# Transposing the quantised row tiles of the second batch by DMA in a fused quantised product and 3-bit feed-forward kernel

### Which function is being tuned?

```python
def fake_quant(x, scale, zp):
    q = jnp.clip(jnp.round(x / s + z), 0.0, 255.0)
    return (q - z) * s

def _L0_xattn_ref(x1, x2, x1_scale, x1_zp, x2_scale, x2_zp):
    q1 = fake_quant(x1, x1_scale, x1_zp)
    q2 = fake_quant(x2, x2_scale, x2_zp)
    return jnp.matmul(q1, q2)

def _L0_ffn_ref(x, weight_q3, weight_norm, bias):
    w = _block_dequantize_3bit(weight_q3, weight_norm).reshape(OUT_FEATURES, IN_FEATURES)
    return jnp.einsum('bsi,oi->bso', x, w) + bias

x = x + _L0_xattn_ref(_layernorm(x, axis=-1), ctx_4096, ...)     # ctx_4096: (2, 2048, 2048)
x = x + _L0_ffn_ref(_layernorm(x, axis=-1), ...)
```

### What was edited?

For the row tiles of the second batch, TensorE's transposes and ScalarE's copies are left out. ScalarE's instruction stream issues one transposing DMA per tile from `rows` to `u1T`, 128 x 2048 float16. It waits until the tile is in `rows` and, beyond the first, until the transfer of the tile before has landed. VectorE waits for the transfer two tiles back before it writes a slot of `rows` anew. In stage 4 TensorE waits for the transfers instead of the evictions.

```diff
             def transposed_x(pair, slot, b):
                 m = pair * 2 + slot
+                if m >= RT:
+                    act.wait_ge(u1_ready, m + 1)
+                    if m > RT:
+                        act.wait_ge(u1T_moved, 16 * (m - RT))
+                    act.dma_start(u1T_rows(b, m - RT * b, None).rearrange("p (t m) -> p t m", m=P),
+                                  rows[:, slot], transpose=True).then_inc(u1T_moved, 16)
+                    return
                 for a in range(2):
                     act.wait_ge(u1T_done, m * 2 + (a + 1))
                     act.activation(u1T_rows(b, m - RT * b, a), tp[a][:, :], ACT.Copy).then_inc(u1T_ready, 1)
...
                 elif y == 0:
-                    act.wait_ge(u1T_done, 2 * NT)
+                    act.wait_ge(u1T_moved, 16 * RT)
...
             def take_x(pair, slot):
                 m = pair * 2 + slot
                 dve.wait_ge(x_rounded, m + 1)
-                if not (isinstance(m, int) and m < 2):
+                if m >= RT + 2:
+                    dve.wait_ge(u1T_moved, 16 * (m - RT - 1))
+                elif m >= 2:
                     dve.wait_ge(u1T_done, m * 2 - 2)
                 TS(rows[:, slot], x_q, 255.0, c1, ALU.min, ALU.subtract).then_inc(u1_ready, 1)
...
             def product1(h, i, s, j):
                 b = s // NC
                 if s % NC == 0:
-                    pe.wait_ge(u1T_ready, (j * I + (RT * b + i + 1)) * 2)
+                    if b == 0:
+                        pe.wait_ge(u1T_ready, (j * I + (i + 1)) * 2)
+                    else:
+                        pe.wait_ge(u1T_moved, (j * I + (i + 1)) * 16)
...
                         if s == WPREP - 1 and j == 1 and i == I - 1:
                             pe.wait_ge(shift_ready, WPREP)
-                            pe.wait_ge(u1T_ready, 2 * NT)
+                            pe.wait_ge(u1T_ready, 2 * RT)
                             pe.wait_ge(rowsum_ready, 1)
                             transpose_weights(0)
                         product1(h, i, s, j)
-                        if s in (1, 2) and i < 2:
-                            transpose_x(h + 2, i)
```

More of the change, by code:

```diff
@@ L161, in build @@
         u1T_ready = sem("u1T_ready")
+        u1T_moved = sem("u1T_moved")
         rowsum_done = sem("rowsum_done")
```

### Where does the old version spend its time?

One profiled execution on the slowest core, in us unless ns is written; L12 is line 12 of the kernel. 1 busy time (PEld: TensorE's weight loads), 2 busy tenths in 40 slices (PEclk: granted clock), 3 DMA queues, 4 the chain that ended last, 5 costly groups with the idle time before them and its releaser, 6 DMA issues.

```text
span 1049.3 us, 12697 instructions
## 1 busy us (share of the span) xinstructions
PE 969.6 (92%) x4856; PEld 444.3 (42%) x4856; DVE 612.1 (58%) x961; ACT 328.3 (31%) x150; POOL 1.6 (0%) x10
## 2 busy tenths in 40 slices
PE   1899999999886295999999999999999999999998
PEld 0454444444332142544444444444444444444443
DVE  6868756667679557879377762652743735624111
ACT  4777653323644312213333303303213123030000
POOL 0000000000000000000000000000000000000000
PEclk9899999999988697999999999999999999999999
DMA  8899877898555642121355533424525334324110
GB/s 320 311 358 354 301 235 255 287 320 295 201 100 116 113 103 70 48 73 40 121 141 132 139 73 117 123 46 134 128 52 140 76 104 120 77 67 95 52 48 30
DMA packets 131460, 155.17 MB, mean 148 GB/s; under 512 B 76000, under 2 KB 78048, under 8 KB 127200
## 3 DMA queue, kind: packets, MB, share of 16 engines
q1 hardware_dynamic: 50208, 102.26, 31.6%
q10 hardware_dynamic: 81216, 52.43, 18.8%
HBM read 104.34 MB, written 33.55 MB: 131 GB/s over the span
## 4 chain that ended last, share of the span: by engine, by line
PE 79%; DVE 7%; issue 5%; ACT 4%; DMA 4%; ACTq 0%; SPq 0%; DVEq 0%
PE acc L1011 20%; PE acc L1012 20%; PE acc L1013 20%; PE acc L981 15%; ACT full L420 2%; PE acc L986 1%; DMA yT<-full 1%; DVE full L664 1%; ACT full L363 1%; DVE W L712 1%; DVE bn_x L566 1%; DMA x_scratch<-resid 1%; DMA W<-in_x 1%; ACT full L371 1%; PE psC L966 1%
## 5 line engine op out<-in xcount | busy, mean ns | idle before, releaser
L1011 PE MATMUL acc<-W,yT 128*128 128x512 f16 (+1 forms) x1024 | 388.3, 379 | 0.0
L1012 PE MATMUL acc<-W,yT 128*128 128x512 f16 (+1 forms) x1024 | 388.1, 379 | 0.0
L1013 PE MATMUL acc<-W,yT 128*128 128x512 f16 (+1 forms) x1024 | 388.1, 379 | 0.0
L981 PE MATMUL acc<-W 128*128 128x512 f16 x1024 | 237.6, 387 | 9.0 <-DVE resid L629 8.7
L888 DVE SCALAR_TENSOR_TENSOR resid<-acc,drv,resid 128x512 f32<-128x512 f32 x64 | 48.1, 751 | 259.1 <-PE acc L1013 257.6
L981 PEld LDWEIGHTS acc<-W 128*128 (+1 forms) x1024 | 99.2, 99 | 131.7 <-issue 26.3
L1013 PEld LDWEIGHTS acc<-W,yT 128*128 128x128 f16 x1024 | 100.2, 98 | 120.9 <-issue 0.3
L1011 PEld LDWEIGHTS acc<-W,yT 128*128 128x128 f16 x1024 | 100.3, 98 | 120.5
L1012 PEld LDWEIGHTS acc<-W,yT 128*128 128x128 f16 x1024 | 100.2, 98 | 120.5
L420 ACT ACTIVATE rows<-scratch,small 128x2048 f16<-128x2048 f32 x6 | 57.1, 9512 | 162.5 <-DMA yT<-rows 162.5
L420 ACT ACTIVATE rows<-full,small 128x2048 f16<-128x2048 f32 x6 | 57.0, 9505 | 154.9 <-DMA yT<-rows 140.0
(11 more groups left out here) (100 smaller groups left out, 538.6 us busy)
## 6 DMA issues: line engine op xcount, KB each, us to landing
yT<-in_ctx ACTq DMA_DIRECT2D x26, 1024.0 KB, 7.6
resid<-in_x SPq DMA_DIRECT2D x64, 256.0 KB, 5.6
x_scratch<-resid SPq DMA_DIRECT2D x64, 256.0 KB, 4.9
resid<-x_scratch SPq DMA_DIRECT2D x64, 256.0 KB, 4.0
out<-resid SPq DMA_DIRECT2D x64, 256.0 KB, 2.4
W<-in_x SPq DMA_DIRECT2D x8, 1024.0 KB, 9.5
W<-in_x ACTq DMA_DIRECT2D x8, 1024.0 KB, 7.4
yT<-in_ctx SPq DMA_DIRECT2D x6, 1024.0 KB, 13.5
```

The lines of the kernel that those rows point to most:

```text
L981: nc.tensor.matmul(acc[i][:, :], u1T_rows(s // NC, r, None)[:, t * P:(t + 1) * P], u2[:, s % 2, t, :], start=(t == 0), stop=False)
L1011: nc.tensor.matmul(acc[bank][:, :], yh, wh, start=(t == 0), stop=False)
L1012: nc.tensor.matmul(acc[bank][:, :], yh, wl, start=False, stop=False)
L1013: last = nc.tensor.matmul(acc[bank][:, :], yl, wh, start=False, stop=(t == T - 1))
```

### What were the times without the change?

| | |
|---|---|
| median of 3 runs | 1051.96 us (1050.12 to 1052.04) |
| profiled execution | 1051.16 us, its span 1049.3 us, granted TensorE clock 0.974 |
| busy: TensorE / VectorE / ScalarE | 969.6 us (92%) / 612.1 us (58%) / 328.3 us (31%) |
| the chain that ended last | PE 79%, DVE 7%, issue 5%, ACT 4%, DMA 4% |
| transposes of the 16 row tiles, bank tpA | 128 of them, the median of one 219 ns |
| their evictions from tpA by ScalarE | 16, the median of one 1024 ns |

### What happened to the run time?

New time over old: 1.0331, so slower.

The kernel after took 1086.26 us (median of 4 runs, 1085.11 to 1090.59) against 1052.0 us before (1050.12 to 1052.26): a ratio of 1.0331, 95% interval 1.0304 to 1.0358. It is slower by 34 us, where 1055 us and a range up to 1069 us had been forecast.

A forecast was written before the change was run, and what follows sets the result against it. The prediction took TensorE as the limit in stages 1 and 2: 7.2 us saved there, used up by ScalarE's waits, 3.1 us and 0.1 us beyond the slack, so +3 us on 1052.0 us: 1055 us, range 1043 to 1069 us.

The forecast's parts named there:

- The gain: Stages 1 and 2: eight tiles of 0.90 us leave TensorE, 7.2 us; kept whole, 1044.8 us.
- The mechanism: Stages 1 and 2: ScalarE waits for a pair's first transposed tile to land before issuing the second, delaying the next context rounding.
- The sum: Whole kernel: the savings of stages 1 and 2 used up by waits, +3 us in all, 1055 us.
- wait terms: ScalarE's waits: 6.5 us in stage 1 and 3.5 us in stage 2, beyond the slack 3.1 and 0.1 us.
- one slack of 3.4 us: Stage 1: the next context block was ready 3.4 us ahead of TensorE's start on it; stage 2 was assumed the same.
- The 3.4 us for a transpose with nothing ahead of it: Stages 1 and 2: estimated landing time of one transpose, half the 6.7 us of the later ones twice as large.
- contention could cost more: Stages 1 and 2: transposes contending with the loads could cost more than the forecast carried; no size given.

### Why was the prediction wrong?

**The main cause.** The kernel became 34 us slower because transposing by DMA costs far more than moving the bytes, and ScalarE and VectorE wait for it. Before, stages 1 and 2 lasted 77 us with TensorE always busy and the DMA engines busy 0.87 of the time. After, ScalarE's stream was held for 5.11 us as a median by the issue of each transpose, a pair's first tile landed only 12.73 to 18.90 us after its issue, and ScalarE came to the next stage's context so late that TensorE waited 16.22 us and 10.89 us for it. With plain copies of the same 0.5 MB tiles in the transposes' place, and the same waits, the ratio to the kernel before was 1.0061, with transposes 1.0331: the transposing itself is 28 us. A copy was issued in 0.51 us as a median, and a pair's first landed after 7.9 to 11.1 us. No other way to issue the transposes helped much: from SyncE's queue the ratio was 1.0248, with the first tile ahead of the context load 1.0252, without ScalarE's wait for the landing 1.0248 (of two runs).

**The gain: right.** Eight tiles at 0.90 us were to leave TensorE, 7.2 us. With the transposes left out altogether, stages 1 and 2 were 3.55 and 3.57 us shorter, and the ratio was 0.9938 (0.9908 to 0.9968), 6.5 us.

**The mechanism: half right.** The prediction said that ScalarE would stand still until a pair's first tile had landed, and that the next context block would be late for TensorE. It is so: four landings of 14.42, 18.90, 13.23 and 12.73 us lie on the chain of waits. The prediction had nothing for the issue's hold on ScalarE, nor for VectorE, which waited 24.7 us until the transposes had read the slots of `rows`; TensorE waited 8.2 us for VectorE's sums in turn.

**The sum: wrong in its wait terms.** It was +3 us, from a wait 3.1 us beyond the slack in stage 1 and 0.1 us beyond it in stage 2, with the 7.2 us used up. First, it counted one wait for each stage, set against one slack of 3.4 us, though each stage has two half-steps with a wait in each. Second, the waits were too short. For the tile behind an x load and a context load it had 13 us, and that tile took 18.90 us. For stage 2 it had 3.5 us, because no x load is in the queue there; but a context load is issued 0.5 us ahead of the first tile there too, and the landings took 13.23 and 12.73 us. The 3.4 us for a transpose with nothing ahead of it came closer: the second tiles of the pairs landed after 4.3 to 5.3 us. So stage 2 was to begin 3.1 us later than before and began 22.4 us later (139.19 against 116.77 us). Third, no term stood for the time that a transpose takes from its issuer and from the DMA engines, and "contention could cost more" put no number on it.

Both could have been read in the kernel before, from a quiet window in which one transpose of 1 MB is the only traffic. First the window (us, busy time of the engines, then granted clock, DMA share and GB/s), then the issue (start us, busy us):

```profile
746.00:753.00 7.00, 7.00 (x34) 3.21 (x33) 6.47 (x24) 0.00 (x0) 0.00 (x0) 1.00 0.80 150
```

```profile
746.69 4.72 ACTq L428 DMA_TRANSPOSE yT<-rows  x1
```

0.80 of 7 us is 5.6 us of packet time, so an estimate for half the size is 2.8 us, and half of 4.72 us, 2.4 us, of the issuer's stream. Eight times 2.8 us is 22.4 us, with 10 us free in the two stages: a loss of some 12 us was to be feared, if nothing could move into other stages.

**What of it is DMA time.** The queues' packets took 528.8 us of all 16 engines' time before and 567.3 us after, 38.4 us more; with plain copies they took 12.9 us more. Adding these to the 67.0 us of packet time in the two stages (0.87 x 77) gives 105 us for the transposes and 80 us for the copies; the two stages lasted 111 us and 82 us. But the sum is arithmetic and not the cause shown. With eight such transposes added to the kernel before, from SyncE's queue and read by nobody, it gives 67.0 + 29.4 = 96 us, and the stages lasted 83.9 us. So a shortage of the DMA engines' time doesn't by itself account for 34 us; that ScalarE and VectorE wait for the transfers is part of it.

**Where the 41 us of loss go.** From the kernel without the transposes (0.9938) to the kernel after (1.0331) is 0.0393, or 41 us. Plain copies with all waits account for 13 us of it; the transposing for the other 28 us. Split another way: issued from SyncE's queue the transposes lose 1.0248 - 0.9938 = 0.0310, 33 us. Of these about 19 us were lost also when nobody read them (1.0181), by traffic, by the hold on SyncE and by two waits of ScalarE for them; that leaves 14 us for the waits of those that use them. The remaining 9 us go with ScalarE's stream as the issuer. These steps come from different kernels, and their sum supposes that the parts don't depend on each other, which no run tested.

**A small part is the clock.** Before, TensorE's granted clock was 1.00 throughout stages 1 and 2; after, the mean was 0.84, between its levels of 1.2 and 2.4 GHz. Behind the wait of 16.22 us the sixteen column-sum matmuls took 6.07 us in place of 3.63 us. Stage 3, which has no transposes, took 33.96 us in place of 31.04 us behind the wait of 10.89 us; with the transposes on SyncE's queue there was no wait at its start, and it took 31.04 us. So those 2.4 and 2.9 us go with the waits.

What stays open: how much of the 28 us is the hold at the issue and how much the DMA engines' time. The hold isn't only a shortage of the engines, as it was 4.72 us for 1 MB with nothing else moving; but for a tile of half that size it was 7.1 to 9.6 us directly behind a context load and 1.8 to 3.1 us when the tile before had just landed, and no run changed the one cost without the other.

### What carries over to other kernels?

Before work is moved to the DMA engines, take the free share times the length of the stage, and set the new transfers against it at a price read as share times window of one like them in a quiet stretch; a landing time isn't that price. Read the hold at the issue from the same stretch. Here 10 us were free and 22 us (quiet price) to 38 us (measured) were asked for, to take 7.2 us from TensorE. That is a warning and not a forecast of the time: who waits for the transfer decides what it costs. Whether the same transposes would pay in a stage with idle DMA engines wasn't tested.

Count a wait in each turn of a loop against the slack of the whole stage, not once, and look for what is issued just ahead of each transfer. And a queue is a poor suspect while its neighbour gives nearly the same time: the other queue, and a place ahead of the context load, moved the ratio only from 1.033 to 1.025.

### What did the runs show of the hardware?

- A transposing transfer of 128 x 2048 float16, SBUF to SBUF, went out as 2080 packets of some 252 bytes and added 4.8 us of packet time on all 16 engines beside other traffic (3.7 us when added to the kernel before); a plain copy of it went out as 144 packets and added 1.6 us. The Trainium skill, Advanced Engine Details and Errata, section X-Bar Transpose (TRN2), states that "TRN2 transpose DMAs are as fast as regular DMAs". The runs here, from SBUF to SBUF, differ: three times the packet time, and 28 us between the two kernels. The measurement decides.
- The issue of a transpose isn't free to its engine: 5.11 us as a median and up to 9.56 us on ScalarE's stream, 4.82 us from SyncE's, where the plain copy took 0.51 us. With the queues quiet, a transpose of twice the size took 4.72 us. The engine's later instructions stand behind it.
- Transposes delay what is issued behind them on their own queue: with eight of them added to SyncE's queue, which also carries the loads and stores of resid, VectorE waited 20.1 us for resid in stages 1 and 2 in place of 1.3 us. On ScalarE's queue, which had none of them, the context loads landed after 7.8 us as a median (8.0 us before) and the x loads after 9.7 us (8.3 us before).
- The DMA share of a window can pass 1 in its midst: 1.04 in stages 1 and 2 of that kernel, and 1.08 over 33 us with the first tile ahead of the context load. It adds up packets' times, which overlap.
